# Four orders drawn up again and a run of unread transposes ahead of three projections, in a group-norm and convolution kernel

### What does this kernel compute?

```python
def _L0_conv_ref(x, conv1_w, conv1_b, convl_w, convl_b, conv2_w, conv2_b, H_w, H_b):
    xc = conv2d(transpose(x, (0, 3, 1, 2)), conv1_w, conv1_b)       # 768 -> 16 channels, 1x1
    h = jnp.mean(xc, axis=(2, 3)) @ H_w.T + H_b                     # 4 experts
    g = softmax(where(top-2 of h, h, -inf))
    for i in range(E):                                              # resize up, 3x3 conv, resize down
        up = conv2d(resize(xc, 2 ** i), convl_w, convl_b)
        experts.append(resize(up, xc.shape))
    out = jnp.sum(jnp.stack(experts) * g, axis=0)
    return transpose(conv2d(out, conv2_w, conv2_b))                 # 16 -> 768 channels, 1x1

x = x + _L0_conv_ref(_gn(x), ...)      # _gn: 32 groups over (H, W, 24 channels), eps 1e-5
```

### What was edited?

All four written orders are replaced; what is loaded, computed and stored, and the slots that it uses, stay the same. A run of `WARM_UP` transposes, whose result nothing reads, comes ahead of the first product of samples 12, 13 and 6, behind a wait for that sample's variance. The statistics can now take pieces singly for the first `SINGLE` samples; `SINGLE` is 0, so the helpers `stats_parts`, `slots_of_part`, `stats_input` and `stats_buffer_free` give the pieces and counts of before, and the buffer `stats` has one part more that is not used.

```diff
+SINGLE = 0
+
+WARM_UP = 14
+WARMED = {12, 13, 6}
...
 TRANSFERS = """
...
-L2.7:1 L1.0:5 L1.1:2 L1.2:3 L1.3:1 L1.4:7 S3.0.0 S3.0.1 S3.1.0 S3.1.1 R3.2.0:4.0 R3.2.1:4.1 R3.3.0:0.0 L1.5:6 L1.6:12
-R3.3.1:0.1 S3.2.0 S3.2.1 S3.3.0 L1.7:10 R3.4.0:4.0 S3.3.1 R3.4.1:4.1 R3.5.0:0.0 R3.5.1:0.1 S3.4.0 S3.4.1 R3.6.0:4.0
+L2.7:1 L1.0:5 L1.1:2 L1.2:3 L1.3:1 L1.4:7 S3.0.0 S3.0.1 S3.1.0 R3.2.0:4.0 R3.2.1:4.1 L1.5:6 S3.1.1 S3.2.0 R3.3.0:0.0
+R3.3.1:0.1 L1.6:12 L1.7:10 S3.2.1 S3.3.0 S3.3.1 R3.4.0:4.0 R3.4.1:4.1 R3.5.0:0.0 R3.5.1:0.1 S3.4.0 S3.4.1 S3.5.0
...
-S13.7.1 S15.0.0 S15.0.1 S15.1.0 S15.1.1 S15.2.0 S15.2.1 S15.3.0 S15.3.1 S15.4.0 S15.4.1 R12.0.0:10.0 R12.0.1:6.0
-S15.5.0 S15.5.1 S15.6.0 S15.6.1 S15.7.0 S15.7.1 R12.1.0:6.1 S12.0.0 S12.0.1 R12.1.1:10.1 R12.2.0:9.0 R12.2.1:9.1
+S13.7.1 S15.0.0 S15.0.1 S15.1.0 S15.1.1 S15.2.0 S15.2.1 S15.3.0 S15.3.1 S15.4.0 R12.0.0:10.0 R12.0.1:6.0 R12.1.0:6.1
+S15.4.1 S15.5.0 S15.5.1 S15.6.0 S15.6.1 R12.1.1:10.1 S15.7.0 S15.7.1 R12.2.0:9.0 R12.2.1:9.1 S12.0.0 S12.0.1
...
 PE_ORDER = """
...
-V T12.0-1 Z12 M12.0-1 T12.2-5 M12.2-4 T12.6-8 M12.5-6 T12.9-10 M12.7-9 T12.11-13 M12.10-12 T12.14-16 M12.13-15
+V T12.0-3 Z12 M12.0-2 T12.4-5 M12.3-4 T12.6-8 M12.5-7 T12.9-11 M12.8-9 T12.12 M12.10 T12.13-14 M12.11-12 T12.15-17
...
-T4.19-21 M4.18-19 T4.22-23 M4.20-21 T8.0 M4.22-23 Z8 T8.1 M8.0-1 T8.2-5 M8.2-4 T8.6-8 M8.5-7 T8.9-11 M8.8-10 T8.12-14
+T4.15-16 M4.13-14 T4.17 M4.15-16 T4.18-19 M4.17-18 T4.20-21 M4.19-20 T4.22-23 T8.0 Z8 M4.21-23 T8.1-4 M8.0-1 T8.5 M8.2
...
-X0.0-1 T13.0-1 E0.0-1 Z13 M13.0-1 T13.2-5 M13.2-4 T13.6-8 M13.5-7 T13.9-11 M13.8-10 T13.12-14 M13.11-12 T13.15-16
+T13.0-3 E0.1 Z13 M13.0-2 T13.4 M13.3 T13.5-7 M13.4 T13.8 M13.5 T13.9 M13.6-7 T13.10 M13.8 T13.11 M13.9-10 T13.12
...
-E14.24-25 C15.1-2 E14.26-27 C15.3-4 E14.28-29 C15.5-6 E14.30-31 X13.0-1 E13.0-13 X13.2 E13.14-15 X13.3 C12.0 E13.16-17
-C12.1 E13.18-19 C12.2 E13.20-21 C12.3 E13.22-23 C12.4 E13.24-25 C12.5 E13.26-27 C12.6 E13.28-31 X15.0-1 E15.0-13 X15.2
-E15.14-15 X15.3 E15.16-31 X12.0-1 E12.0-13 X12.2 E12.14-15 X12.3 E12.16-31
+E13.14-15 X13.3 E13.16-28 C12.0 E13.29 C12.1 E13.30-31 X15.0-1 E15.0-13 X15.2 E15.14-15 X15.3 E15.16-29 C12.2
+E15.30-31 C12.3-6 X12.0-1 E12.0-13 X12.2 E12.14-15 X12.3 E12.16-31
...
-        stats = sb("stats", [P, CHUNKS, G, 6])
+        stats = sb("stats", [P, CHUNKS + 1, G, 6])
...
             def project(a, n):
...
                 if n == 0:
+                    pe.wait_ge(xc_copied, AI[a])
+                    if a in WARMED:
+                        pe.wait_ge(variance_ready, AI[a] + 1)
+                        for _ in range(WARM_UP):
+                            nc.tensor.transpose(img_ps[:, 0:P], ident[:, :], ident[:, :])
                     pe.wait_ge(w1_ready, AI[a] + 1)
-                    pe.wait_ge(xc_copied, AI[a])
```

More of the change, by code:

```diff
@@ L60 @@
[L60 to L74, removed]
@@ new lines @@
+R4.3.0:11.1 S4.1.0 S4.1.1 R4.3.1:3.0 R4.4.0:3.1 S4.2.0 S4.2.1 S4.3.0 R4.4.1:4.0 S4.3.1 R4.5.0:4.1 R4.5.1:11.0
+R4.6.0:11.1 S4.4.0 S4.4.1 R4.6.1:3.0 S4.5.0 S4.5.1 R4.7.0:3.1 R4.7.1:4.0 S4.6.0 S4.6.1 S4.7.0 L14.2:11 L14.3:3 S4.7.1
+S7.0.0 S7.0.1 S7.1.0 L14.4:4 L14.5:2 S7.1.1 S7.2.0 S7.2.1 L14.6:10 S7.3.0 S7.3.1 S7.4.0 S7.4.1 S7.5.0 R5.0.0:6.0
+L14.7:12 S7.5.1 S7.6.0 L6.0:7 L6.1:1 R5.0.1:6.1 S7.6.1 S7.7.0 S7.7.1 S5.0.0 L6.2:5 R5.1.0:6.0 L6.3:0 S5.0.1 L6.4:10
+R5.1.1:6.1 L6.5:12 L6.6:2 L6.7:4 S5.1.0 L10.0:3 L10.1:11 R5.2.0:6.0 L10.2:8 S5.1.1 L10.3:9 R5.2.1:6.1 S5.2.0 L10.4:2
@@ new lines @@
+R5.3.0:6.0 L10.5:4 S5.2.1 L10.6:10 R5.3.1:6.1 L10.7:12 S5.3.0 S5.3.1 R5.4.0:6.0 R5.4.1:6.1 L11.0:0 S5.4.0 L11.1:5
+S5.4.1 R5.5.0:6.0 R5.5.1:6.1 L11.2:1 R5.6.0:12.0 S5.5.0 R5.6.1:12.1 S5.5.1 R5.7.0:6.0 S5.6.0 R5.7.1:6.1 S5.6.1 S5.7.0
+R6.1.0:12.0 R6.1.1:12.1 R6.2.0:6.0 S5.7.1 S6.0.0 S6.0.1 R6.2.1:6.1 R6.3.0:7.0 R6.3.1:7.1 S6.1.0 S6.1.1 S6.2.0
+R6.4.0:12.0 S6.2.1 R6.4.1:12.1 S6.3.0 R6.5.0:6.0 R6.5.1:6.1 R6.6.0:7.0 S6.3.1 S6.4.0 S6.4.1 S6.5.0 R6.6.1:7.1
+R6.7.0:12.0 S6.5.1 S6.6.0 R6.7.1:12.1 S6.6.1 L11.3:6 S6.7.0 S6.7.1 L11.4:7 L11.5:12 S10.0.0 S10.0.1 S10.1.0 S10.1.1
@@ new lines @@
+S10.2.0 S10.2.1 L11.6:3 R10.7.0:8.0 R10.7.1:8.1 L11.7:11 S10.3.0 S10.3.1 S10.4.0 S10.4.1 S10.5.0 R9.0.0:9.0 S10.5.1
+L15.0:2 L15.1:4 S10.6.0 S10.6.1 S10.7.0 R9.0.1:9.1 S10.7.1 S9.0.0 R9.1.0:8.0 L15.2:10 R9.1.1:8.1 R9.2.0:9.0 S9.0.1
+L15.3:3 S9.1.0 S9.1.1 R9.2.1:9.1 R9.3.0:8.0 R9.3.1:8.1 S9.2.0 L15.4:11 R9.4.0:9.0 S9.2.1 L15.5:12 R9.4.1:9.1 S9.3.0
+S9.3.1 S9.4.0 R9.5.0:8.0 R9.5.1:8.1 R9.6.0:9.0 S9.4.1 S9.5.0 S9.5.1 R9.6.1:9.1 R9.7.0:8.0 R9.7.1:8.1 S9.6.0 S9.6.1
+S9.7.0 S9.7.1 L15.6:9 L15.7:8 S11.0.0 S11.0.1 S11.1.0 S11.1.1 S11.2.0 R11.5.0:0.0 S11.2.1 S11.3.0 R11.5.1:0.1
@@ new lines @@
+R11.6.0:5.0 R11.6.1:5.1 R11.7.0:6.0 R11.7.1:1.0 S11.3.1 S11.4.0 S11.4.1 S11.5.0 R8.0.0:1.1 R8.0.1:6.1 S11.5.1 S11.6.0
+R8.1.0:7.0 R8.1.1:7.1 S11.6.1 S11.7.0 R8.2.0:0.0 S11.7.1 R8.2.1:0.1 R8.3.0:5.0 R8.3.1:5.1 S8.0.0 R8.4.0:6.0 S8.0.1
+S8.1.0 S8.1.1 R8.4.1:6.1 R8.5.0:7.0 S8.2.0 R8.5.1:1.0 S8.2.1 S8.3.0 S8.3.1 R8.6.0:1.1 S8.4.0 R8.6.1:7.1 R8.7.0:0.0
+R8.7.1:0.1 S8.4.1 S8.5.0 R14.0.0:5.0 R14.0.1:5.1 R14.1.0:6.0 R14.1.1:6.1 R14.2.0:7.0 S8.5.1 S8.6.0 S8.6.1 S8.7.0
+S8.7.1 R14.2.1:1.0 R14.3.0:1.1 R14.3.1:7.1 R14.4.0:0.0 S14.0.0 S14.0.1 S14.1.0 R14.4.1:0.1 R14.5.0:5.0 S14.1.1 S14.2.0
@@ new lines @@
+T8.22 M8.20-21 Z3 T8.23 T3.0 M8.22-23 T3.1-2 G0 M3.0 T3.3 M3.1-3 H0 T3.4-8 M3.4-6 T3.9-10 M3.7-8 T3.11-13 M3.9-11
+T3.14-16 M3.12-14 T3.17-18 M3.15-16 T3.19-21 M3.17-19 T3.22-23 M3.20-21 T2.0-2 M3.22-23 Z2 C3.0-2 T2.3 C3.3-6 M2.0-1
+T2.4 X3.0 T2.5 M2.2-4 X3.1 E3.0-1 T2.6 M2.5 E3.2-3 T2.7 E3.4 T2.8 E3.5 T2.9 E3.6 M2.6 E3.7 T2.10-11 M2.7-8 T2.12 M2.9
+T2.13 M2.10-11 T2.14 E3.8-9 M2.12 T2.15-17 M2.13-14 E3.10 M2.15 E3.11 M2.16-17 T2.18-22 M2.18-20 E3.12 T2.23 M2.21
+E3.13 X3.2 M2.22 E3.14 M2.23 E3.15 C2.0 X3.3 C2.1-3 E3.16-22 Z1 E3.23 T1.0 C2.4-6 T1.1 M1.0 E3.24 T1.2 E3.25 T1.3
@@ new lines @@
+E0.22 C4.0-2 E0.23-25 M7.0 C4.3-5 E0.26-27 M7.1 C4.6 E0.28-29 T7.2-3 E0.30 T7.4 E0.31 X4.0-1 E4.0 M7.2-3 E4.1-2 M7.4
+T7.5-8 M7.5-8 T7.9-10 E4.3-11 M7.9-10 T7.11-12 E4.12-13 M7.11-12 T7.13 X4.2 T7.14 M7.13 E4.14 M7.14 E4.15 T7.15-16
+X4.3 T7.17 M7.15-16 T7.18-20 E4.16 M7.17 E4.17 M7.18-19 T7.21-22 E4.18-21 M7.20 E4.22 T7.23 M7.21-22 E4.23 M7.23
+E4.24-27 C7.0 E4.28 C7.1-3 E4.29 C7.4-5 E4.30-31 C7.6 X7.0-1 E7.0-13 X7.2 E7.14-15 X7.3 E7.16-18 C5.0 E7.19-20 C5.1-2
+E7.21-28 C5.3-4 E7.29 C5.5-6 E7.30-31 X5.0-1 E5.0-1 T14.0 Z14 T14.1-2 E5.2 T14.3-4 M14.0 T14.5 M14.1 T14.6 M14.2-4
@@ new lines @@
+E5.3 M14.5 E5.4 M14.6 T14.7-10 M14.7 T14.11 M14.8 E5.5 T14.12 M14.9 T14.13 M14.10-11 T14.14-15 E5.6 M14.12 E5.7
+M14.13-14 T14.16-17 M14.15-16 T14.18-20 M14.17 T14.21 M14.18-20 T14.22-23 T6.0 M14.21-22 T6.1 M14.23 T6.2 Z6 E5.8 T6.3
+E5.9 M6.0-1 T6.4-5 M6.2-4 T6.6-7 M6.5 T6.8 E5.10-11 M6.6-7 T6.9-10 M6.8-9 T6.11-12 M6.10-11 T6.13 M6.12 T6.14 E5.12-13
+M6.13 X5.2 M6.14 T6.15-18 M6.15 T6.19 E5.14 M6.16-18 T6.20 E5.15 T6.21-22 M6.19-20 T6.23 X5.3 M6.21-23 E5.16-18 C6.0-1
+T10.0-1 E5.19 C6.2 Z10 T10.2 C6.3 T10.3 C6.4 T10.4 M10.0-2 E5.20 T10.5 E5.21-22 M10.3 C6.5 T10.6 E5.23 T10.7 E5.24
@@ new lines @@
+M10.4-6 C6.6 T10.8-10 E5.25 M10.7-9 E5.26-27 T10.11-12 E5.28-29 M10.10-12 T10.13-15 E5.30 M10.13-14 T10.16-17 E5.31
+X6.0 M10.15 X6.1 E6.0-2 T10.18 E6.3 M10.16 T10.19 E6.4 M10.17 E6.5-6 T10.20 E6.7-8 M10.18-20 T10.21-23 E6.9 M10.21
+E6.10-11 M10.22-23 E6.12-13 X6.2 G2 H2 E6.14-15 X6.3 E6.16-26 C10.0-1 E6.27 C10.2-4 E6.28 C10.5 E6.29 C10.6 E6.30-31
+X10.0-1 E10.0-5 C9.0 E10.6 C9.1 E10.7-13 X10.2 E10.14-15 X10.3 E10.16-25 C9.2-3 E10.26-27 C9.4-6 E10.28-30 T11.0-1
+E10.31 X9.0 T11.2 Z11 X9.1 E9.0-1 T11.3-4 M11.0 T11.5-6 M11.1-4 T11.7 E9.2 M11.5 E9.3 T11.8-9 M11.6 T11.10 E9.4-5
@@ new lines @@
+M11.7-9 T11.11 E9.6 T11.12 E9.7 M11.10-11 T11.13-16 M11.12-14 T11.17 E9.8 M11.15 E9.9 T11.18-19 M11.16 T11.20 E9.10
+M11.17 T11.21-22 M11.18-19 E9.11 M11.20-21 T11.23 M11.22 E9.12-13 X9.2 M11.23 E9.14-15 X9.3 E9.16-17 C11.0-6 E9.18-26
+C8.0 E9.27-31 X11.0-1 E11.0-7 C8.1 E11.8-13 X11.2 E11.14-15 X11.3 C8.2-6 T15.0 E11.16-18 T15.1 E11.19 Z15 T15.2
+E11.20-21 M15.0 E11.22 M15.1 T15.3 E11.23 M15.2 E11.24 T15.4-6 M15.3 E11.25 M15.4-5 T15.7 E11.26 T15.8-11 M15.6-8
+E11.27-28 M15.9-10 E11.29-31 X8.0-1 E8.0 M15.11 E8.1-4 T15.12-13 M15.12 T15.14 M15.13 T15.15 M15.14 T15.16-17 E8.5-6
@@ L166 @@
[L166 to L169 removed]
+S12.0.28-31 S12.1.28-31 S12.2.28-31 S12.3.28-31 T12.0-2 D12 S0.0.28-31 T12.3-4 S0.1.28 T12.5-7 S0.1.29 T12.8 S0.1.30
@@ new lines @@
+T12.9 S0.1.31 T12.10 S0.2.28 T12.11-13 S0.2.29-30 T12.14-15 S0.2.31 S0.3.28 T12.16-19 S0.3.29 T12.20-21 S0.3.30-31
+T12.22-23 D0 S4.0.28 T0.0-1 I12 T0.2-4 S4.0.29 T0.5-6 S4.0.30-31 S4.1.28-29 T0.7-8 S4.1.30-31 S4.2.28-29 T0.9 S4.2.30
+T0.10-18 S4.2.31 S4.3.28 T0.19-20 S4.3.29-31 T0.21-23 T4.0 S8.0.28 I0 D4 T4.1 S8.0.29 T4.2 S8.0.30 T4.3-4 S8.0.31
+T4.5-6 S8.1.28-29 T4.7-10 S8.1.30-31 T4.11 S8.2.28 T4.12-15 S8.2.29 T4.16 S8.2.30-31 S8.3.28 T4.17-18 S8.3.29 T4.19-20
+S8.3.30-31 T4.21-23 S3.0.28 T8.0 D8 S3.0.29 T8.1-2 I4 S3.0.30-31 T8.3-4 S3.1.28-29 T8.5-6 S3.1.30 T8.7-10 S3.1.31
@@ new lines @@
```

(45 more changed lines are left out.)

180 lines of the change are left out of this document (64 added, 116 removed).

### Where does the old version spend its time?

How to read it: one execution, slowest core, us unless ns; L and a number is a source line. 1 busy time by engine, 2 the same in 40 slices (tenths; PEclk the granted TensorE clock), 3 DMA queues, 4 the chain that set the end, 5 groups by cost and what they waited for, 6 DMA issues and landing times.

```text
span 1491.2 us, 24053 instructions
## 1 busy us (share of the span) xinstructions
...
## 2 busy tenths in 40 slices
PE   0688998998988689889986799879597898876853
...
DVE  6778788678559877685496886449685855454843
...
PEclk9899999999997799979977899967798789976855
DMA  9788886499999978999999998999999999999999
GB/s 341 251 336 314 299 304 253 160 409 339 401 384 387 401 288 301 387 368 414 400 393 403 408 389 296 375 411 353 406 382 317 361 413 415 413 415 416 411 406 365
...
## 3 DMA queue, kind: packets, MB, share of 16 engines
...
HBM read 337.12 MB, written 201.33 MB: 361 GB/s over the span
## 4 chain that ended last, share of the span: by engine, by line
PE 40%; DMA 31%; DVE 15%; SPq 5%; ACT 4%; issue 4%; DVEq 0%; ACTq 0%
DMA x_sb<-in_x 22%; PE ring_ps L651 17%; DMA out<-x_sb 9%; DVE x_sb L960 9%; PE img_ps L664 9%; PE conv_ps L716 7%; PE ring_ps L747 5%; DVE stats L881 3%; SPq L483 2%; SPq L493 2%; ACT xT L769 2%; SPq L486 1%; ACT unread_squares L786 1%; ACT unread_copy L788 1%; PE ring_ps L735 1%
## 5 line engine op out<-in xcount | busy, mean ns | idle before, releaser
L960 DVE TENSOR_TENSOR x_sb<-x_sb,ring_ps 128x768 f32<-128x768 f32 x512 | 460.0, 949 | 290.1 <-DMA x_sb<-in_x 165.5
L881 DVE BATCH_NORM_STATS2 stats<-x_sb 128x6 f32<-128x192 f32 x1792 | 474.4, 344 | 65.5 <-DMA x_sb<-in_x 38.7
L769 ACT COPY xT<-ring_ps 128x1024 f32<-128x1024 f32 x384 | 377.3, 1013 | 208.2 <-PE ring_ps L651 175.3
L651 PE MATMUL ring_ps<-ident,x_sb 128*128 128x128 f32 x3072 | 405.5, 291 | 39.2 <-DMA x_sb<-in_x 25.8
L651 PEld LDWEIGHTS ring_ps<-ident,x_sb 128*128 128x128 f32 x3072 | 365.7, 150 | 105.1 <-issue 75.0
L747 PE MATMUL ring_ps<-w,es 128*128 128x512 f32 (+1 forms) x1024 | 324.3, 439 | 95.5 <-DVE x_sb L960 82.5
L747 PEld LDWEIGHTS ring_ps<-w,es 128*128 128x128 f32 x1024 | 190.3, 231 | 207.1 <-DVE x_sb L960 141.7
L664 PE MATMUL img_ps<-xT,w 128*32 128x256 f32 x3072 | 214.6, 399 | 52.4 <-DVE w L911 48.5
L716 PE MATMUL conv_ps<-xc,band 128*128 128x1 f32 (+8 forms) x1120 | 223.4, 346 | 6.6 <-issue 4.3
L614 POOL TENSOR_TENSOR band<-taps,masks 128x640 f32<-128x640 f32 (+1 forms) x112 | 133.0, 1203 | 448.1 <-PE conv_ps L716 444.3
L716 PEld LDWEIGHTS conv_ps<-xc,band 128*128 128x128 f32 x1120 | 160.2, 198 | 78.9 <-issue 72.7
...
## 6 DMA issues: line engine op xcount, KB each, us to landing
x_sb<-in_x SPq DMA_DIRECT2D x128, 1536.0 KB, 11.7
out<-x_sb SPq DMA_DIRECT2D x256, 768.0 KB, 12.2
x_sb<-in_x SPq DMA_DIRECT2D x172, 768.0 KB, 13.3
...
wl_raw<-in_L_conv_convl_w SPq DMA_DIRECT2D x8, 9.0 KB
gate_w<-in_L_conv_H_w SPq DMA_DIRECT2D x8, 0.2 KB
...
b_raw<-in_L_conv_conv_b SPq DMA_DIRECT2D x2, 3.0 KB
```

Source lines behind the costliest of these rows:

```text
L651: last = nc.tensor.transpose(ring_ps[:, buf, q, half * P:(half + 1) * P], slot("L", a, 2 * c + half)[:, q, k * P:(k + 1) * P], ident[:, :])
L769: nc.scalar.copy(xT[:, at % XT], ring_ps[:, TURN["T", a, n] % RING]).then_inc(xT_copied, 1)
L881: ins = nc.vector.bn_stats(stats[:, c, g, :], two_slots(n0, n1, g))
L960: nc.vector.tensor_tensor(x_sb[:, n, 2 * half + q % 2, :], x_sb[:, n, 2 * half + q % 2, :], flat_ps[:, TURN["E", b, t] % RING, 0:D], ALU.a ...
```

### What were the times without the change?

| what | before |
|---|---|
| time, median of 3 (us) | 1488.0 (1486.47 to 1491.37) |
| profiled execution, its own time (us) | 1492.88 |
| its span (us) | 1491.2 |
| mean granted TensorE clock, share of full speed | 0.858 |
| busy: TensorE, VectorE, ScalarE, GpSimd | 80%, 69%, 45%, 21% |
| HBM traffic over the span | 361 GB/s |
| TensorE's wait for the folded weights (`M` on `DVE w L911`) | 48.5 us, 13 times |
| TensorE's wait for the statistics (`Z` on `DVE stats L885`) | 37.2 us, 7 times |
| queue's wait for the transposes to free a slot (L483) | 321.4 us, 52 times |

### What was predicted before the run?

TensorE was taken to bound the early part, the DMA queue the end. From 1488 us, 18, 7 and 2 us of gains came off and 6 us for the tail was added: 1467 us, range 1448 to 1489.

### Did it help?

Run time went down by 1.1%.

| what | before | after |
|---|---|---|
| time, median (us) | 1487.24 (4 runs, 1485.14 to 1491.37) | 1473.18 (4 runs, 1465.27 to 1475.42) |
| profiled execution, its own time, span (us) | 1492.88, 1491.2 | 1475.19, 1473.5 |
| mean granted clock | 0.858 | 0.876 |
| `M` waits for the folded weights | 48.5 us, 13 times | 1.0 us, 2 times |
| `Z` waits for the statistics | 37.2 us, 7 times | 6.4 us, 5 times |

The ratio of the times is 0.9893, with a 95% interval of 0.9848 to 0.9937: faster by about 1.1%.

What follows compares the result with a forecast made beforehand.

Steps and rivals of the forecast that it cites:

- The bound: Whole kernel: TensorE sets the pace early, the DMA queue limits the end at 405 GB/s; early gains move the rest forward.
- The stretch in between: Between the early samples and the end: bound by the DMA, counted at zero, with some spread for moved loads and stores.
- One reading: Early stretch: TensorE was said to spend 36.56 of 37 us on its two projections.
- the early gain: Early samples: 3 to 4.5 us each, about 18 us for 0, 4, 8, 3, 2 and some 7 for 13, 9, 5.
- the mechanism: Early samples: the sum, ahead of three products and four more transposes, puts 1.4 and 3.8 us of work under the fold.
- most of the idle time goes: TensorE's idling before a sample's first product, 3.45 us in the example, mostly disappears, with some of the slow transposes.
- The unread transposes: Before the first products of three samples: fourteen transposes keep TensorE busy, counted at 2 us in all.
- the fold's remainder: What is left of VectorE's fold before the first product; the fourteen transposes were to run inside it.
- The tail: At the end: five late parts of the last convolution delay the last sample's adds up to 20 us; counted as 6 us lost.
- The price of a part: At the end: one part of the last convolution was taken as 4.69 us at the clock there.

### Why was the prediction right, and where it was not?

The prediction was 1467 us, with 1448 to 1489 as its range; the kernel takes 1473.18 us, 14 us less than before.

**Main cause.** The change is faster because TensorE no longer idles while VectorE folds the group statistics into the first convolution's weights: the sum of the moments stands further ahead in TensorE's order, and ScalarE's statistics pieces are spread so that its copies are ready behind the fold. With these two edits alone, on six samples, the kernel took 1475.70 us against 1488.18; with either one alone it gained nothing. In the whole change TensorE's wait for those weights went from 48.5 us to 1.0 us. With the new orders up to the fold of sample 5 alone, and the old ones behind it, the kernel took 1464.85 us against 1489.27 (ratio 0.9836). With the new orders behind that fold alone it took 1503.92 us (ratio 1.0097). The change gains about 24 us early and gives 15 us back late; the 10 us between them and the 14 us of the whole change agree within the scatter of the runs (its interval is 9 to 23 us).

**The bound was right.** The prediction said that TensorE sets the pace early and that whatever it gains there moves all that follows. In the traces the lead was 30.4 us when the weights of sample 5 were folded and still 28.0 us at the fold of sample 15, 612 us later. The stretch in between was counted at zero, and it cost 2.4 us. One reading was loose: the 36.56 us of 37 in which TensorE is busy early are all of its work, the transposes and sums with the products, and not two projections.

**The size of the early gain was near, the mechanism lacked a half.** The forecast was 18 us for samples 0, 4, 8, 3 and 2 and 7 us for 13, 9 and 5, by moving the sum of the moments ahead of products and transposes. The leads in the traces are 19.6 us when the weights of sample 2 were folded and 30.4 us at the fold of sample 5. That the total came near is luck in part: from one fold to the next the lead grew by 0.3 us up to sample 0 and 0.1 us up to sample 9, and by 6.5 us up to sample 13, where 3 to 4.5 us a sample had been taken. Another 2.7 us stand at the fold of sample 12, the first, for which nothing had been counted but its share of the unread transposes. But "most of the idle time goes" when the sum stands ahead does not hold by itself. With the sums of six samples put ahead, and nothing else, the kernel took 1491.42 us against 1489.58: no gain. Over the span TensorE's wait for the folded weights fell from 48.5 to 26.5 us and its wait for ScalarE's copies rose from 3.7 to 25.1 us. ScalarE ran eight statistics pieces in one block of 6.6 us ahead of the copies that the next products need. With these pieces spread among the copies alone, the kernel took 1491.11 us against 1488.18, again no gain. With both edits it took 1475.70 us (ratio 0.9928). The prediction had read TensorE's order and left out ScalarE's, which the change rearranges in the same places. About half of the early lead (15 of 30 us at the fold of sample 5) is shown to come from this pair; the other half belongs to the merged order as a whole and was not taken apart. In the stretch where it gains most, between the folds of samples 1 and 13, waits of 5.0 us for weights and 13.5 us for statistics have shrunk to nothing and to 0.4 us.

The Trainium skill, page "Perfetto Trace Analysis", section "Optimization Strategies", advises that where the matmul engine idles, one works on the engines that block the critical path. The trace agrees, and shows that the engine behind has to be worked on too: at sample 8 the 3.45 us of waiting for VectorE went when the sum stood ahead, and 4.31 us of waiting for ScalarE came in its place.

**The unread transposes were counted at 2 us, and this is not shown.** Without the fourteen ahead of samples 12, 13 and 6 the changed kernel took 1475.95 us, 2.8 us more than with them, which lies inside the spread of the runs; at the fold of sample 5 the trace without them stands at 556.0 us and three traces with them at 554.8 to 556.0 us. At the first sample they do what was said: the granted clock from 50 to 55 us is 1.00 with them and 0.82 without, 24 matmuls behind the fold take 1.50 us instead of 2.13 us, and 16 transposes 1.97 us instead of 2.96 us. On sample 13 the step failed that they run inside the fold's remainder: they ran slowly themselves, 3.22 us, and the first product started 0.8 us after the weights were there. The 24 products behind them took 1.60 us instead of 2.79 us, so the loss was made good.

The Trainium skill, page "TensorE: Matmul & The Clock Gate", section "Part 4: PE-mode transpose", says that the full clock does not engage for a transpose in TensorE's transpose mode. The trace lists the fourteen as matmuls against the identity and does not show the mode; if they are such transposes, it disagrees. At sample 12 they ran at 123 ns each (1.72 us) at a granted clock of 1.00, and the products behind them took 63 ns instead of 89 ns. At sample 13 the granted clock was 0.50 while they ran and 0.94 in the 1.5 us behind them; without them it was 0.50 over the same 24 products.

**The tail was seen, and put too low.** The prediction took 6 us off for the last convolution's parts, now behind the last tiles of sample 15. In the traces the changed kernel takes 306.3 us from the fold of 15 to the end, against 296.0, so 10.3 us. The price of a part was wrong: 4.69 us is the first and dearest of the sample's seven parts, and in the same trace of before the next six take 1.17 or 2.74 us each. In the changed kernel the five late ones take 3.76 us and, for the other four, 6.08 us: 9.8 us, where five of 4.69 us make 23.5 us (the prediction said up to 20). So the tail lost more than was taken off although its parts cost less. VectorE then stands 10.37 us ahead of the last sample's low half, with three adds of sample 15 waiting behind it, as the timeline of the changed kernel shows (L752 a part of the convolution, L851 its high half on ScalarE, L996 the low half on VectorE):

```profile
1395.54 3.76 PE L752 MATMUL conv_ps<-xc,band 128*128 128x448 f32 x10
...
1399.94 6.08 PE L752 MATMUL conv_ps<-xc,band 128*128 128x64 f32 x40
...
1406.06 0.69 ACT L851 ACTIVATE es_hi<-conv_ps,bias_es 128x512 fp32r<-128x512 f32 x1 [20.97 <-PE conv_ps L752]
...
1406.78 0.75 DVE L996 SCALAR_TENSOR_TENSOR es_lo<-conv_ps,bias_es,es_hi 128x512 fp32r<-128x512 f32 x1 [10.37 <-ACT es_hi L851]
...
1410.80 2.95 PE L783 MATMUL ring_ps<-w,es 128*128 128x512 f32 x7 [0.28 <-ACT es L863]
```

Whether this, or the order of loads and stores, makes the 10 us is not settled. With all old orders from the fold of 15 on, the kernel took 1467.60 us, and 298.8 us for the end. With the old order of loads and stores alone it took 1466.09 us, but its trace, of the longest of its four runs, still shows 309.1 us for the end. In the traced executions the sum is 30.4 - 2.4 - 10.3 = 17.7 us, against 27 - 6 = 21 us in the forecast; the medians differ by 14.1 us.
